# A slots' table in three pieces, row scatters placed otherwise, and a second scatter semaphore

## The chip, the cores and the metric

The kernel runs on one core of one Trainium2 chip. The metric is the device time of one execution, in microseconds (us). Before the change it was 403.06 us, the median of three runs that lie between 399.54 and 404.37 us.

## The reference

One layer of gated cross attention and one of a mixture of experts, on 64 x 64 = 4096 tokens of width 128 (`x`) and as many context rows (`ctx`):

```python
x = x + tanh(g_xattn) * cross_attention(ctx, layernorm(x))     # 16 heads of 8, within each of 64 sequences of 64
xf = layernorm(x)
gates = sigmoid(xf @ Wg)                                       # 8 experts
vals, idx = top_k(gates, 2); vals = vals / vals.sum(-1)
shared = (silu(xf @ Ws1) * (xf @ Ws3)) @ Ws2                   # every token
routed = sum over the token's 2 experts e of  w_e * ((silu(xf @ We1[e]) * (xf @ We3[e])) @ We2[e])
x = x + tanh(g_ffn) * (shared + routed) / 3
```

Everything is float32. Products of the second layer are made of a high and a low part of each operand (three matmuls for one).

## The kernel before, in words

**Attention.** The tokens are 32 tiles of 128. Steps t = -3 to 37 each do another stage of several tiles: scores of tile t, its softmax and output one and two steps later, then for tile t - 4 the factor of the second norm (`rstd2`, on POOL, L732) and the normed rows (`c_sb`, VectorE, L1137), for tile t - 5 their transpose (TensorE, L1377), its high part (`xT_hi`, ScalarE) and low part (`xT_lo`, POOL, L737), for tile t - 6 the gates' logits. From t = 32 (`NT`) on no scores are left: the steps 32 to 37 drain the pipeline.

**Routing and scatter.** The tiles are routed in four groups of eight. VectorE finds both experts of each token (`routing`), TensorE ranks the tokens within their experts, VectorE turns the ranks into row numbers (`places`, semaphore `pos_ready`). POOL then writes each tile's rows twice into the table `expert_rows` in HBM, once for each pick (`scatter`, L683): two indirect DMAs a tile, 64 in all. Tiles 0 to 13 go one a step; 14 to 19 in the steps 32 to 37, both picks at the end of the step's work on POOL; 20 to 31 behind the steps. Tiles 24 to 31 are the late group. All scatters add 16 to the semaphore `scattered`; the late ones start when all early ones have landed (`MOST`).

**Expert units.** Then come 35 units: five of the shared expert (512 tokens each, chunks 0 to 4), 27 of slots, and three more of the shared expert. A slot is a block of rows of one expert. Slots 0 to 6 (units 5 to 11) are the first 256 rows of experts 0 to 6, and need only early rows unless an expert has few of them (`need`). Slots 7 to 25 are found from the counts of the tokens: which expert, from which row, as `slot_table` works out on VectorE (`slot_e`, `slot_at`, then `slot_w` and `slot_row` for SP; semaphore `slots_ready`). They need all rows. In unit n TensorE turns the rows of the slot raised in unit n + 1 (`turn_rows`, L1449), does the up products of the units raised now (L1409 to L1411), turns the sums of unit n - 1 (L1460) and does the down products of unit n (L1435 to L1437). Unit 3 turns the slots 0 and 1, unit 4 slot 2, and so on to slot 7 in unit 9. ScalarE takes silu (L874), the high part of the products (L881), sums and rows. VectorE, in unit n: what the unit has of routing, places, table or one part of `shares` (units 2 to 6), then `low_rows` of the turned slot (low part of the rows L1208, and `y_at` L1210, which adds to `rows_lo`), then the products (L1183), the sums of the unit before (L1219 or L1224), and the products' low parts (L1190).

**SP** issues in this order, each waiting for its semaphores: rows of slots 0 to 3 (L553), after `need_ready` and all early scatters; after `slots_ready` the weights of the first three found slots (L565, two DMAs each); rows of slots 4 and 5 (each when the buffer's earlier slot has passed `low_rows`); weights of the fourth; then rows and weights in turn.

The order of every engine is written out in the program; only semaphores join them.

Of the kernel before, what the change touches and what calls it, by code (L numbers as in the profile page):

```python
# [29 lines left out]
def gated_attention_and_experts(nc, x, ctx_in, g_xattn, g_ffn, ln1_g, ln1_b, ln2_g, ln2_b,  # L30
# [54 lines left out]
    MOST = 16 * 2 * LATE_FROM  # L85
    ALL = 16 * 2 * NT
# [13 lines left out]
    with ExitStack() as stack:  # L100
# [203 lines left out]
        scattered = sem("scattered")  # L304
        first_totals = sem("first_totals")
# [179 lines left out]
        def scatter_tiles(t):  # L485

            if 18 <= t < NT:
                return range(t - 18, t - 17)
            return {NT: [14], NT + 1: [15], NT + 2: [16], NT + 3: [17], NT + 4: [18], NT + 5: [19]}.get(t, [])
# [14 lines left out]
        def _(sp):  # L504
# [35 lines left out]
            def load_rows(s):  # L540
# [3 lines left out]
                if d is None:  # L544
                    landed = sp.value_load(need[0:1, e:e + 1], min_val=MOST, max_val=ALL)
                    sp.wait_ge(scattered, landed)
                else:
                    sp.wait_ge(scattered, ALL)
# [20 lines left out]
            for s in range(XBUF):  # L569
                load_rows(s)  # L570
# [4 lines left out]
            for s in range(XBUF, XBUF + 2):  # L575
                load_rows(s)
# [31 lines left out]
        def _(pool):  # L608
# [66 lines left out]
            def scatter(i):  # L675
# [4 lines left out]
                if i == LATE_FROM:  # L680
                    pool.wait_ge(scattered, MOST)
                for k in range(2):
                    pool.indirect_dma_start(out=xs, out_offset=bass.IndirectOffsetOnAxis(pos[:, k, i:i + 1], 0),  # L683
                                            in_=c_sb[:, i, :], in_offset=None).then_inc(scattered, 16)
# [32 lines left out]
            def step(t, b):  # L717
# [12 lines left out]
                if within(i):  # L730
                    pool.wait_ge(var2_done, i + 1)
                    pool.tensor_tensor(rstd2[:, b:b + 1], var2_eps[:, b:b + 1], minus_half[:, 0, 0:1],  # L732
                                       ALU.pow).then_inc(scale2_ready, 1)
                i = t - 5
# [5 lines left out]
                if within(i) and not scatter_tiles(t):  # L740
# [14 lines left out]
                for i in scatter_tiles(t):  # L755
                    scatter(i)
# [10 lines left out]
            def unit(n):  # L767
                if n == TAIL_UNIT:
                    for i in range(20, 24):
# [157 lines left out]
        def _(dve):  # L927
# [98 lines left out]
            def slot_table():  # L1026

                def over(v, shape, axis):
                    return v.unsqueeze(axis).broadcast_to(shape)
                dve.wait_ge(totals_ready, 1)  # L1030
                everyone = [P, 2, E, JMAX]
                then(dve.tensor_tensor(cmp_j[:, :, :, :],
                                       p_totals.unsqueeze(1).unsqueeze(3).broadcast_to(everyone), more_than[:, :, :, :],
                                       ALU.is_gt))
# [17 lines left out]
                                              in1=before_it[:, 0, :], op0=ALU.min, op1=ALU.add))  # L1052
                shape = [P, DYN, STARTS]
# [3 lines left out]
                then(dve.tensor_reduce(slot_e[:, :], weighed[:, :, :], AX_X, ALU.add))  # L1057
# [461 lines left out]
```

## Time and profile before

| what | us |
|---|---|
| median of three runs | 403.06 |
| the profiled execution, as timed | 403.95 |
| its span | 402.2 |
| TensorE busy (matmuls) | 333.4 |
| VectorE busy | 323.7 |
| ScalarE busy | 249.6 |
| POOL busy | 264.7 |
| POOL busy with the 64 row scatters (L683) | 64.9 |
| mean of one row scatter | 1.014 |
| steps of the attention, about | 0 to 228 |
| units, then the combination of the sums | 228 to 402 |

The span runs from the first to the last instruction; the timed value is 1.75 us above it. PE is TensorE, PEld its weight loads, DVE VectorE, ACT ScalarE, POOL GpSimd, SP the queue that issues DMAs. TensorE's matmuls are pipelined and overlap in the rows, so starts say more than durations there. In a chain of waits a row is a stretch in which the thing named was what the end waited for. L553 stands for a line of the kernel before.

### The profile page before, as it was taken

How to read it: one execution, taken by the hardware profiler on the slowest of the kernel's cores; microseconds unless marked ns; L12 is line 12 of the kernel's file. 1: busy time of each engine (PE TensorE's matmuls, PEld its weight loads, DVE VectorE, ACT ScalarE, POOL GpSimd, SP SyncE). 2: the span in 40 equal slices, each digit the busy share in tenths (PEclk: the TensorE clock that was granted, in tenths of full speed). 3: DMA queues.
4: the chain of work that ended last, by engine and by line, in shares of the span. 5: the costliest groups of instructions: out<-in, count | busy, mean ns of one | idle time of the engine just before them, and what ended most of it. 6: DMA issues, size and time to landing. Idle time of an engine off the chain costs nothing.

```text
span 402.2 us, 10850 instructions
## 1 busy us (share of the span) xinstructions
PE 333.4 (83%) x3758; PEld 260.1 (65%) x3758; DVE 323.7 (80%) x864; ACT 249.6 (62%) x592; POOL 264.7 (66%) x372
## 2 busy tenths in 40 slices
PE   0599999999979999899985687998999999888800
PEld 0266667666747777677765465897888888777600
DVE  3378999889998999999998297898677777765667
ACT  1256788888865877567755433666666666555680
POOL 3384686768745798688775876776477777777200
PEclk9999999999997999699998596999999999999965
DMA  3969299991100000001010113855677766741747
GB/s 85 296 200 402 76 383 389 398 358 45 42 2 2 17 28 28 17 23 35 23 33 19 45 52 86 310 168 159 191 248 264 243 237 235 273 172 51 255 183 209
DMA packets 40468, 63.13 MB, mean 157 GB/s; under 512 B 5888, under 2 KB 25216, under 8 KB 40416
## 3 DMA queue, kind: packets, MB, share of 16 engines
q1 hardware_dynamic: 34288, 52.81, 38.0%
q0 software_dynamic: 4544, 9.38, 7.1%
q8 instruction: 30, 0.49, 0.5%
q10 hardware_dynamic: 1584, 0.27, 0.4%
q14 instruction: 22, 0.18, 0.1%
HBM read 17.39 MB, written 30.11 MB: 118 GB/s over the span
## 4 chain that ended last, share of the span: by engine, by line
PE 50%; POOL 12%; DVE 12%; issue 12%; ACT 10%; DMA 3%; DVEq 0%; SPq 0%; ACTq 0%; POOLq 0%
POOL expert_rows L683 9%; PE ps L1350 6%; PE ps L1409 5%; PE ps L1411 5%; PE ps L1410 5%; PE ps L1301 4%; PE ps L1339 3%; PE ps L1369 2%; ACT c_sb L919 2%; PE ps L1360 2%; PE ps L1437 2%; PE ps L1436 2%; PE ps L1435 2%; DVE row_max L1117 2%; PE ps L1460 2%
## 5 line engine op out<-in xcount | busy, mean ns | idle before, releaser
L683 POOL DMA_INDIRECT expert_rows<-c_sb,pos x64 | 64.9, 1014 | 18.8 <-issue 16.6
L1183 DVE TENSOR_TENSOR prob<-ps,probT 128x512 f32<-128x512 f32 x55 | 37.5, 690 | 26.8 <-ACT probT L874 13.2
L874 ACT ACTIVATE probT<-ps 128x512 f32<-128x512 f32 x55 | 32.6, 599 | 32.6 <-PE ps L1411 25.4
L725 POOL TENSOR_TENSOR k_mask<-k_st,head_mask 128x512 f32<-128x512 f32 x32 | 33.6, 1049 | 27.8 <-ACT k_st L838 27.6
L1117 DVE TENSOR_REDUCE row_max<-ps 128x16 f32<-128x1024 f32 x32 | 39.1, 1222 | 13.4 <-PE ps L1301 13.1
L1301 PE MATMUL ps<-k_mask,qT 32*64 32x256 f32 x512 | 44.7, 420 | 5.3 <-DVE prob L1123 4.5
L763 POOL DMA_INDIRECT token_sums<-probT,y_at x38 | 38.0, 1000 | 16.4 <-issue 10.4
L763 POOL DMA_INDIRECT token_sums<-prob,y_at x40 | 40.1, 1002 | 13.3 <-issue 11.3
L881 ACT ACTIVATE h_hi<-prob 128x512 fp32r<-128x512 f32 x55 | 34.4, 629 | 21.4 <-DVE prob L1183 21.4
L846 ACT ACTIVATE probT<-ps 128x512 f32<-128x512 f32 x64 | 35.1, 595 | 9.1 <-PE ps L1350 9.0
L1123 DVE TENSOR_TENSOR prob<-ps,row_max 128x1024 f32<-128x1024 f32 x32 | 39.2, 1224 | 1.1
L1190 DVE TENSOR_TENSOR h_lo<-prob,h_hi 128x512 fp32r<-128x512 f32 x55 | 36.1, 690 | 3.6 <-ACT h_hi L881 3.3
L808 ACT ACTIVATE prob<-prob 128x1024 f32<-128x1024 f32 x32 | 33.8, 1057 | 6.5 <-DVE prob L1123 6.4
L1350 PE MATMUL ps<-ident,prob 128*128 128x128 f32 x256 | 35.9, 287 | 0.0
L1350 PEld LDWEIGHTS ps<-ident,prob 128*128 128x128 f32 x256 | 31.5, 150 | 0.0
L1160 DVE RECIPROCAL inv_sum<-ps 128x128 f32<-128x128 f32 x32 | 30.3, 946 | 0.7 <-PE ps L1386 0.7
L1409 PE MATMUL ps<-xT_hi,w_hi 128*128 128x512 f32 (+1 forms) x64 | 24.5, 383 | 5.4 <-DVE prob L1183 4.1
L737 POOL TENSOR_TENSOR xT_lo<-xT_f,xT_hi 128x128 fp32r<-128x128 f32 x32 | 15.1, 471 | 18.4 <-ACT xT_f L861 18.4
L1409 PE MATMUL ps<-xT_hi,wbuf_hi 128*128 128x512 f32 (+1 forms) x60 | 21.9, 365 | 2.2 <-issue 2.2
L1301 PEld LDWEIGHTS ps<-k_mask,qT 32*64 32x64 f32 x512 | 13.9, 136 | 14.7 <-issue 9.9
L1411 PE MATMUL ps<-xT_hi,w_lo 128*128 128x512 f32 (+1 forms) x64 | 23.2, 363 | 0.0
L1410 PE MATMUL ps<-xT_lo,w_hi 128*128 128x512 f32 (+1 forms) x64 | 23.2, 362 | 0.0
(207 smaller groups left out, 971.5 us busy)
## 6 DMA issues: line engine op xcount, KB each, us to landing
expert_rows<-zeros SPq DMA_DIRECT2D x35, 520.0 KB, 5.6
wbuf_hi<-w_hi SPq DMA_DIRECT2D x15, 384.0 KB, 2.7
wbuf_lo<-w_lo SPq DMA_DIRECT2D x15, 384.0 KB, 3.3
c_sb<-expert_rows SPq DMA_DIRECT2D x12, 260.0 KB, 2.9
w_raw<-in_L_ffn_We_dram SPq DMA_DIRECT2D x24, 128.0 KB, 4.6
c_sb<-token_sums SPq DMA_DIRECT2D x8, 256.0 KB, 4.3
xT_lo<-token_sums SPq DMA_DIRECT2D x8, 256.0 KB, 5.1
out_dram<-x_sb SPq DMA_DIRECT2D x8, 256.0 KB, 2.4
```

The lines of the kernel that those rows point to most:

```text
L683: pool.indirect_dma_start(out=xs, out_offset=bass.IndirectOffsetOnAxis(pos[:, k, i:i + 1], 0), in_=c_sb[:, i, :], in_offset=None).then_inc ...
L763: pool.indirect_dma_start(out=ys, out_offset=bass.IndirectOffsetOnAxis(y_at[:, s, k:k + 1], 0), in_=yrows(s)[:, k * D:(k + 1) * D], in_off ...
L846: act.activation(probT[:, m, pairs, :].rearrange("p h q -> p (h q)"), p_pT[:, half, :], ACT.Copy).then_inc(probT_done, 1)
L1117: dve.tensor_reduce(row_max[:, b, :], p_s, AX_X, ALU.max).then_inc(max_done, 1)
L1123: dve.tensor_tensor(prob[:, b, :, :], p_s, row_max[:, b, :].unsqueeze(2).broadcast_to([P, HEADS, L]), ALU.subtract).then_inc(s_shifted, 1)
L1183: dve.tensor_tensor(h[:, q % 2, :], ps[:, up_bank(q, 1), :], act_g[:, q % 2, :], ALU.mult).then_inc(h_done, 1)
L1190: dve.tensor_tensor(h_lo[:, q % 4, :], h[:, q % 2, :], h_hi[:, q % 4, :].bitcast(F32), ALU.subtract).then_inc(low_done, 1)
L1301: last = pe.matmul(ps[o, 2 + g, HG * L * part:HG * L * (part + 1)], qT[c, b, o], k_mask[c, b, s, :, :].rearrange("p h k -> p (h k)"), star ...
L1350: last = pe.transpose(ps[:, 4 + half, (hp % 4) * P:(hp % 4 + 1) * P], flat[:, hp * P:(hp + 1) * P], ident[:, :])
L1409: pe.matmul(o, w_up(n, False, which, f), xT_hi[:, c, 0:w], start=True, stop=False)
L1410: pe.matmul(o, w_up(n, False, which, f), xT_lo[:, c, 0:w], start=False, stop=False)
L1411: last = pe.matmul(o, w_up(n, True, which, f), xT_hi[:, c, 0:w], start=False, stop=True)
```

## The change

Four things. First, VectorE's `slot_table` becomes four functions: `take_totals` (the comparison that reads the counts from PSUM; it stays in unit 1 and now releases `turn_rows` of slot 0), `slot_starts` (unit 2), `slot_experts` and `slot_rows` (both unit 3). The five parts of `shares` move from units 2 to 6 to units 4 to 8. Second, in the steps from 32 on a tile's first pick goes out ahead of that step's `xT_lo`, its second pick at the step's end; tiles 14, 15 and 16 go in the steps 32, 33 and 35, tiles 17 to 23 behind the steps. Third, the late scatters signal a semaphore of their own, `scattered_late`, together with the very first scatter (so that a slot with enough early rows has something constant to wait for); they no longer wait for the early ones to land. Fourth, SP loads the rows of six slots, not four, before it waits for the table and loads weights.

```diff
-    MOST = 16 * 2 * LATE_FROM
-    ALL = 16 * 2 * NT
+    MOST = 16 * (2 * LATE_FROM - 1)
+    SENT_ONE = 16
+    LATE = SENT_ONE + 16 * 2 * (NT - LATE_FROM)
...
-            return {NT: [14], NT + 1: [15], NT + 2: [16], NT + 3: [17], NT + 4: [18], NT + 5: [19]}.get(t, [])
+            return {NT: [14], NT + 1: [15], NT + 3: [16]}.get(t, [])
...
-                    landed = sp.value_load(need[0:1, e:e + 1], min_val=MOST, max_val=ALL)
-                    sp.wait_ge(scattered, landed)
+                    landed = sp.value_load(need[0:1, e:e + 1], min_val=SENT_ONE, max_val=LATE)
+                    sp.wait_ge(scattered_late, landed)
                 else:
-                    sp.wait_ge(scattered, ALL)
+                    sp.wait_ge(scattered_late, LATE)
...
             sp.wait_ge(scattered, MOST)
-            for s in range(XBUF):
+            for s in range(XBUF + 2):
                 load_rows(s)
             sp.wait_ge(w_split, SPLITS)
             sp.wait_ge(slots_ready, 1)
             for d in range(OWN):
                 load_weights(d)
-            for s in range(XBUF, XBUF + 2):
-                load_rows(s)
...
-            def scatter(i):
+            def scatter(i, picks=(0, 1)):
...
-                if i == LATE_FROM:
-                    pool.wait_ge(scattered, MOST)
-                for k in range(2):
+                if i == GROUPS[1][0]:
+                    pool.wait_ge(scattered_late, SENT_ONE)
+                for k in picks:
                     pool.indirect_dma_start(out=xs, out_offset=bass.IndirectOffsetOnAxis(pos[:, k, i:i + 1], 0),
-                                            in_=c_sb[:, i, :], in_offset=None).then_inc(scattered, 16)
+                                            in_=c_sb[:, i, :], in_offset=None).then_inc(
+                                                scattered_late if i >= LATE_FROM or i == k == 0 else scattered, 16)
...
+                drain = isinstance(t, int) and t >= NT
+                if drain:
+                    for i in scatter_tiles(t):
+                        scatter(i, (0,))
...
-                if within(i) and not scatter_tiles(t):
+                if within(i) and not drain and not scatter_tiles(t):
                     pool.wait_ge(xn2_ready, i + 1)
...
-                    scatter(i)
+                    scatter(i, (1,) if drain else (0, 1))
...
                 if n == TAIL_UNIT:
-                    for i in range(20, 24):
+                    for i in range(17, 24):
                         scatter(i)
...
-            def slot_table():
+            def take_totals():
...
+                dve.tensor_tensor(cmp_j[:, :, :, :], p_totals.unsqueeze(1).unsqueeze(3).broadcast_to(everyone),
+                                  more_than[:, :, :, :], ALU.is_gt).then_inc(totals_taken, 1)
...
                     places(NG - 1)
-                    slot_table()
-                if TAIL_UNIT + 2 <= n < TAIL_UNIT + 7:
-                    shares(n - TAIL_UNIT - 2)
+                    take_totals()
+                if n == TAIL_UNIT + 2:
+                    slot_starts()
+                if n == TAIL_UNIT + 3:
+                    slot_experts()
+                    slot_rows()
+                if TAIL_UNIT + 4 <= n < TAIL_UNIT + 9:
+                    shares(n - TAIL_UNIT - 4)
...
                 else:
-                    pe.wait_ge(slots_ready, 1)
+                    pe.wait_ge(totals_taken, 1)
```

How it moves instructions, first on POOL in the steps 32 to 37. Before, from rstd of tile 29 (step 33) on to the tail (the last row counts the scatters in a row):

```order
L737 TENSOR_TENSOR xT_lo<-xT_f,xT_hi 128x128
L683 DMA expert_rows<-c_sb,pos 35840x130 x2
L732 TENSOR_TENSOR rstd<-var_eps,minus_half 128x1
L737 TENSOR_TENSOR xT_lo<-xT_f,xT_hi 128x128
L683 DMA expert_rows<-c_sb,pos 35840x130 x2
L732 TENSOR_TENSOR rstd<-var_eps,minus_half 128x1
L737 TENSOR_TENSOR xT_lo<-xT_f,xT_hi 128x128
L683 DMA expert_rows<-c_sb,pos 35840x130 x2
L737 TENSOR_TENSOR xT_lo<-xT_f,xT_hi 128x128
L683 DMA expert_rows<-c_sb,pos 35840x130 x28
L763 DMA token_sums<-prob,y_at 22016x128 x4
```

In the changed kernel, from the same point on:

```order
L684 DMA expert_rows<-c_sb,pos 35840x130
L743 TENSOR_TENSOR xT_lo<-xT_f,xT_hi 128x128
L684 DMA expert_rows<-c_sb,pos 35840x130
L734 TENSOR_TENSOR rstd<-var_eps,minus_half 128x1
L743 TENSOR_TENSOR xT_lo<-xT_f,xT_hi 128x128
L734 TENSOR_TENSOR rstd<-var_eps,minus_half 128x1
L684 DMA expert_rows<-c_sb,pos 35840x130
L743 TENSOR_TENSOR xT_lo<-xT_f,xT_hi 128x128
L684 DMA expert_rows<-c_sb,pos 35840x130
L743 TENSOR_TENSOR xT_lo<-xT_f,xT_hi 128x128
L684 DMA expert_rows<-c_sb,pos 35840x130 x30
L769 DMA token_sums<-prob,y_at 22016x128 x4
```

Of a step's two scatters one now stands ahead of `xT_lo`. Step 34 has none, and 30 instead of 28 stand behind the last `xT_lo` (four of the 28 belonged to the steps 36 and 37).

On VectorE, in units 1 and 2. Before, from the last rows of the table in unit 1 to the first part of `shares` in unit 2 (between them unit 1's products, sums and low parts):

```order
L1059 TENSOR_REDUCE slot_at<-norm 128x19
L1060 TENSOR_SCALAR slot_w<-slot_e 128x19
L1061 TENSOR_SCALAR slot_late<-slot_e 128x19
L1062 SCALAR_TENSOR_TENSOR slot_at<-place_at,slot_at 128x19
L1064 TENSOR_SCALAR slot_row<-slot_at 128x19
L1183 TENSOR_TENSOR prob<-ps,probT 128x512 x2
L1219 SCALAR_TENSOR_TENSOR x_sb<-ps,gate,x_sb 128x512
L1190 TENSOR_TENSOR h_lo<-prob,h_hi 128x512 x2
L1006 RECIPROCAL top<-top 128x32
```

In the changed kernel, from the places of unit 1 (`pos`) to the table's first reductions in unit 2:

```order
L1007 CAST pos<-place_of 128x2x8
L1036 TENSOR_TENSOR gate_tmp<-ps,more_than 128x128
L1200 TENSOR_TENSOR prob<-ps,probT 128x512 x2
L1236 SCALAR_TENSOR_TENSOR x_sb<-ps,gate,x_sb 128x512
L1207 TENSOR_TENSOR h_lo<-prob,h_hi 128x512 x2
L1045 TENSOR_REDUCE blocks_of<-gate_tmp 128x16
L1046 TENSOR_TENSOR blocks_of<-blocks_of 128x8
L1048 TENSOR_TENSOR gate_tmp<-earlier,blocks_of 128x144
```

One operation of the table is left ahead of unit 1's products; ten follow them in unit 2 and nine more stand in unit 3 ahead of slot 0's `low_rows`.

On SP, in the changed kernel, where the rows of the slots 4 and 5 now precede the first weights (TENSOR_LOAD and the ISA rows behind it read a value):

```order
L548 TENSOR_LOAD need
L548 ISA x2
L556 DMA c_sb<-expert_rows 128x260
L548 TENSOR_LOAD need
L548 ISA x2
L556 DMA c_sb<-expert_rows 128x260
L562 TENSOR_LOAD slot_w
L562 ISA x2
L568 ISA
L568 DMA wbuf_hi<-w_hi 128x768
```

Before, the six rows of the slots 4 and 5 stood behind the third pair of weights.

## Rows read from the trace of the kernel before

**Rows 1.** The chain of waits in 205 to 290 us: start, us, what ended last.

```profile
229.50 0.99 POOL expert_rows L683
...
243.46 2.33 DMA expert_rows<-c_sb,pos
...
246.55 0.96 POOL expert_rows L683
...
267.05 2.30 DMA expert_rows<-c_sb,pos
...
269.52 2.69 DMA c_sb<-expert_rows
...
272.25 0.66 PE ps L1449 x4
```

**Rows 2.** Timeline of TensorE: start, us, engine, line, operation [idle before, releaser].

```profile
244.03 0.76 PE L1409 MATMUL ps<-xT_hi,w_hi 128*128 128x512 f32 x1 [4.15 <-DVE prob L1183]
...
251.21 0.38 PE L1449 MATMUL ps<-ident,c_sb 128*128 128x128 f32 x2
...
254.27 0.41 PE L1449 MATMUL ps<-ident,c_sb 128*128 128x128 f32 x2
...
269.39 0.38 PE L1449 MATMUL ps<-ident,c_sb 128*128 128x128 f32 x2
```

**Rows 3.** Stretches: length, busy of each engine (count), TensorE's granted clock, DMA share, GB/s.

```profile
228.00:232.30 4.30, 4.30 (x11) 3.43 (x12) 2.18 (x10) 3.39 (x4) 3.50 (x5) 0.50 0.14 46
...
244.00:249.50 5.50, 5.47 (x14) 4.23 (x15) 3.70 (x8) 2.23 (x4) 2.75 (x4) 0.50 0.22 58
...
264.00:272.20 8.20, 8.18 (x69) 7.86 (x67) 7.20 (x21) 5.33 (x12) 6.63 (x6) 1.00 0.48 150
...
285.00:345.00 60.00, 60.00 (x332) 50.58 (x330) 47.56 (x100) 39.38 (x73) 42.52 (x43) 1.00 0.70 241
```

**Rows 4.** Timeline of POOL, last attention steps.

```profile
218.74 0.63 POOL L737 TENSOR_TENSOR xT_lo<-xT_f,xT_hi 128x128 fp32r<-128x128 f32 x1 [1.80 <-ACT xT_f L861]
...
225.37 0.58 POOL L732 TENSOR_TENSOR rstd<-var_eps,minus_half 128x1 f32<-128x1 f32 x1
...
228.87 0.47 POOL L737 TENSOR_TENSOR xT_lo<-xT_f,xT_hi 128x128 fp32r<-128x128 f32 x1
```

**Rows 5.** Timeline of VectorE, 271 to 273 us.

```profile
271.74 0.15 DVE L1210 SCALAR_TENSOR_TENSOR y_at<-second,nowhere 128x2 int32<-128x2 f32 x1
```

**Rows 6.** Timeline of SP's queue, 246 to 265 us, and landing times of its row loads.

```profile
247.07 3.22 SPq L553 DMA_DIRECT2D c_sb<-expert_rows  x4
...
251.17 0.58 SPq L565 DMA_DIRECT2D wbuf_hi<-w_hi  x1
...
258.44 1.77 SPq L553 DMA_DIRECT2D c_sb<-expert_rows  x2
...
260.99 0.50 SPq L565 DMA_DIRECT2D xT_hi<-w_hi  x1
...
261.61 1.76 SPq L565 DMA_DIRECT2D xT_lo<-w_lo  x1
...
264.03 0.34 SPq L553 DMA_DIRECT2D c_sb<-expert_rows  x1
...
DMA to landing us min/median/max: 2.2/2.7/4.1
```

**Rows 7.** Stretches of VectorE's slots' table and of four parts of the shares.

```profile
237.56:243.19 5.63, 2.33 (x13) 1.59 (x11) 5.08 (x19) 0.60 (x1) 4.37 (x5) 0.95 0.14 47
...
246.26:247.04 0.78, 0.78 (x3) 0.64 (x2) 0.75 (x4) 0.07 (x1) 0.49 (x1) 0.50 0.00 0
...
252.68:253.56 0.88, 0.88 (x6) 0.72 (x5) 0.78 (x5) 0.00 (x0) 0.58 (x2) 1.00 1.00 395
...
258.74:259.29 0.55, 0.55 (x7) 0.55 (x6) 0.48 (x5) 0.14 (x1) 0.55 (x1) 1.00 1.04 391
...
262.83:263.35 0.52, 0.52 (x8) 0.52 (x6) 0.48 (x5) 0.21 (x1) 0.52 (x1) 1.00 0.80 273
```

More of the change, by code:

```diff
@@ L304, in gated_attention_and_experts @@
         scattered = sem("scattered")
+        scattered_late = sem("scattered_late")
+        totals_taken = sem("totals_taken")
         first_totals = sem("first_totals")
@@ L1024, in shares, with over, slot_starts @@
                     dve.tensor_tensor(top2[:, :], share_tmp[:, 2, :], share_tmp[:, 3, :], ALU.add).then_inc(shares_ready, 1)
-            def slot_table():
-                def over(v, shape, axis):
-                    return v.unsqueeze(axis).broadcast_to(shape)
+            def take_totals():
                 dve.wait_ge(totals_ready, 1)
                 everyone = [P, 2, E, JMAX]
-                then(dve.tensor_tensor(cmp_j[:, :, :, :],
-                                       p_totals.unsqueeze(1).unsqueeze(3).broadcast_to(everyone), more_than[:, :, :, :],
-                                       ALU.is_gt))
+                dve.tensor_tensor(cmp_j[:, :, :, :], p_totals.unsqueeze(1).unsqueeze(3).broadcast_to(everyone),
+                                  more_than[:, :, :, :], ALU.is_gt).then_inc(totals_taken, 1)
+            def over(v, shape, axis):
+                return v.unsqueeze(axis).broadcast_to(shape)
+            def slot_starts():
+                dve.wait_ge(totals_taken, 1)
                 then(dve.tensor_reduce(blocks_of[:, :, :], cmp_j[:, :, :, :], AX_X, ALU.add))
@@ L1052, in slot_table, with slot_experts @@
                                               in1=before_it[:, 0, :], op0=ALU.min, op1=ALU.add))
+            def slot_experts():
                 shape = [P, DYN, STARTS]
@@ L1057, in slot_table, with slot_rows @@
                 then(dve.tensor_reduce(slot_e[:, :], weighed[:, :, :], AX_X, ALU.add))
+            def slot_rows():
+                shape = [P, DYN, STARTS]
                 then(dve.tensor_tensor(weighed[:, :, :], started[:, :, :], over(key_step[:, :], shape, 1), ALU.mult))
@@ L1069, in needs @@
                 then(dve.tensor_tensor(few[:, :], p_totals, more_than[:, 1, :, 0], ALU.is_lt))
-                dve.tensor_scalar(need[:, :], few[:, :], float(ALL - MOST), float(MOST), ALU.mult,
+                dve.tensor_scalar(need[:, :], few[:, :], float(LATE - SENT_ONE), float(SENT_ONE), ALU.mult,
                                   ALU.add).then_inc(need_ready, 1)
```

## The prediction

> **What bounds the kernel now.** The chain of waits over the drain of the attention and the first expert units comes first [rows 1]. It runs almost wholly over POOL: row scatters back to back from 229.50 us, the last early one issued at 243.46, the late ones from 246.55 to 267.05, each group followed by its landing; then the load of slot 7's rows (2.69 us) and TensorE's transpose of them at 272.25. Twelve scatters lie between 229.50 and 243.46, so one takes (243.46 - 229.50) / 11 = 1.27 us. Sixteen late ones took (267.05 - 246.55) / 15 = 1.37 us each, with other transfers beside them.
>
> POOL's chain is not alone. TensorE's rows [rows 2] show it waiting 4.15 us up to 244.03, while VectorE makes the slots' table; it turns slot 0's rows at 251.21, slot 1's at 254.27, slot 6's at 269.39. In 264 to 272.2 us it is busy 8.18 of 8.20 us [rows 3], so it was at work up to slot 7's turn and hardly stood there. **Two chains arrive together**: POOL's scatters, and TensorE's own work since 244.03. A gain needs both shortened. From 285 us on TensorE is busy 60.00 of 60.00 us [rows 3], so a shift at slot 7 is carried whole to the end.
>
> The granted clock is the third thing: 0.50 in 228.0 to 232.3 and in 244.0 to 249.5 (the lower level, 1.2 GHz), after stretches in which TensorE stood or did little, and 1.00 in 264 to 272.2, where VectorE is busy 7.20 of 8.20 us.
>
> **The drain.** Today POOL takes rstd of the last tile at 225.37, without an idle moment before it, behind both scatters of a tile [rows 4]. The change puts one scatter before xT_lo and one behind, skips a tile at step 34 and moves tiles 17 to 19 behind the steps. Two scatters of 1.27 us less put rstd at 222.8, and everything that hangs on the last logits (routing of the last tiles, units 0 and 1) comes about 2.4 us earlier.
>
> POOL's own work is the same: 14 + 16 scatters in the tail instead of 12 + 16, and two fewer in the steps. The last xT_lo is taken at 228.87 today [rows 4]; two scatters (2.5 us) less put it at about 226.4, the tail begins at 226.9, and the last early scatter is issued at 226.9 + 13 x 1.27 = 243.4, against 243.46. POOL's waits for xT in the drain, 1.80 us for the largest [rows 4], I expect only to change places, since the scatters put into them were POOL's cover later on; if that one went, all below would come 1.8 us earlier (rival 1). **So the early rows land as before**, and the first row load still goes out at 247.07 [rows 6]; it lands 2.2 to 4.1 us later, by the fastest, since the engines are little used then, at 249.3.
>
> **The late signal.** Late scatters no longer wait for the early ones. They start at 243.4 + 1.27 = 244.7 instead of 246.55: POOL's chain is 1.8 us shorter, slot 7's rows are in at 272.2 - 1.8 = 270.4. The bounds are 0, if they run as slowly as the engines allow behind the row loads, and 1.8 + 1.5 = 3.3, if all ran at 1.27.
>
> Here a rule bears. Beside the loads of rows and weights a scatter cost 1.37 us instead of 1.27. By the Trainium skill (DMA: Bandwidth & Descriptors, "Issuing engines are not separate DMA queues") transfers of SP and GpSimd interleave on the same 16 engines, so an earlier start might buy nothing; the sum would then lose the 1.8 us, where the rows of this trace lose only 0.1 per scatter.
>
> **The table in three pieces.** It costs 5.6 us on VectorE after its first comparison [rows 7], which stays in unit 1. The rest follows the products of units 1 and 2, so TensorE's 4.15 us wait goes and units 1 and 2 end 2.4 + 4.1 us earlier or so; at full clock unit 2 also costs less. TensorE would be at slot 0's rows at about 242.5. **They are not there before 249.3.** The new wait is 7 us, and it is what takes the old one's place. Unit 3 begins 251.21 - 249.35 = 1.9 us earlier, no more.
>
> It also begins cold. After the 4.15 us wait the clock was at its lower level for 5.5 us, after the drain for 4.3 [rows 3]. Slot 0's transpose and twelve matmuls take 254.27 - 251.21 = 3.06 us at full clock. With 4.3 us at half, 2.15 of them are done when it rises, the rest ends at 249.35 + 4.3 + 0.9 = 254.55; with 5.5 at half, at 255.15. Slot 1's turn thus comes 0.3 to 0.9 us later than today; I take 0.6. No row shows a wait of 7 us before slot 0; both ends are the rows of the two waits that end cold.
>
> **Shares move by two units**, from 2 to 6 into 4 to 8. Their first four parts take 0.78, 0.88, 0.55 and 0.52 us [rows 7]; the fifth, two operations where the fourth has four, is taken at half of it, 0.25. Unit 4 gets 0.78 for 0.55, unit 5 0.88 for 0.52, unit 6 0.55 for 0.25, units 7 and 8 0.52 and 0.25 for nothing: 0.23 + 0.36 + 0.30 + 0.52 + 0.25 = 1.66 us more in the units between slot 1 and slot 7. VectorE has little room there: after slot 6's products come their remainders, the share, then xT_lo and y_at, and y_at ends at 271.74 + 0.15 [rows 5], while TensorE's last matmuls end at 272.2. In 264 to 272.2 VectorE idles 1.0 us in three units, and its product, ScalarE's h_hi and its own remainder form a ring which a share in between lengthens. Absorbed is 0 to 1.66; I take 0.4, the small gaps in front of the products, since y_at is nearly due.
>
> So y_at is late by 0.6 + 1.66 - 0.4 = 1.86, at 273.75, and TensorE turns slot 7 at 273.85 to 273.95: **+1.7 us** against 272.25. POOL's chain, at 270.4, does not decide.
>
> Here the trace and a rule differ. The Trainium skill (Perfetto Trace Analysis, "Identifying the Most-Contended Engine") takes the most occupied engine for the bound; by it the shares are free beside a TensorE at 8.18 of 8.20, and the sum is that of the second rival.
>
> **Smaller edits.** The removed wait of POOL for xn2 in the drain hid behind its next own wait: 0. Sixteen more on another semaphore costs no instruction. SP loads six slots before the first weights. The sixth waits for slot 1's y_at, now near 256.2; before, the first weights went at 251.17. They are needed only in unit 10, after 275, so their own 5 us are covered. Slot 6's load stands behind them all: today 264.03 - 251.17 - (260.99 - 258.44) = 10.3 us after the first weights with the pair of row loads taken out [rows 6]. So it goes at 256.2 + 0.9 + 10.3 = 267.4, lands 2.7 later at 270.1, and is wanted at 269.39 + 1.6 = 271.0. Covered, by 0.9 us.
>
> **The sum** against the profiled execution's 403.95 us: +1.7 = 405.65, between +0.4 (shares free) and +2.4 (0.9 cold, nothing absorbed). That execution lay 0.9 above the median 403.06. Against the median the forecast is **404.8 us**, its own range 403.5 to 405.5.
>
> **Rivals.**
> 1. *Faster: the clock does not fall, POOL decides.* If TensorE keeps or soon regains 2.4 GHz, slot 7 is turned when its rows land: -1.8, 401.3. For it: the tail is a POOL chain by the rows, and POOL's 1.80 us wait may yet close. Against: the clock was at its lower level behind the 4.15 us wait. It decides if the cold stretch is under 1 us and the shares are absorbed. Extra speed of the scatters gives down to -3.3, 399.8. Chance 0.24.
> 2. *The shares are hidden.* Then only the cold start is left: 272.0 + 0.6 = 272.6, +0.4, 403.5. For it: the 1.0 us idle of VectorE; against: y_at is done only 0.3 us before the end of TensorE's last matmuls. Chance 0.25.
> 3. *Slower: slot 6's rows come late.* SP is held by slot 1 and four weight pairs stand ahead. If its load goes after 271.0 - 2.7 = 268.3, that is 0.9 us beyond my time, TensorE waits. The pair at 261.61 held SP 1.76 instead of some 0.5 us; were the three others held so too, the load would go 3.7 later, land at 273.8, and TensorE lose 2.8 more: +4.5, 407.6. More likely is a third of the 2.8, 405.7. Chance 0.15.
> 4. *The change does not do what it says*: TensorE still waits for VectorE in unit 2. Unit 3 is reached by 249.3 all the same, so this gives the forecast and counts with it.
>
> The forecast has 0.34; 0.02 is left for what is outside.
>
> **How the numbers follow.** The likeliest is 404.8. The range takes in rivals 1 and 2 down to 400.2 (leaving out the scatters' best case), and rival 3 up to 407.6. The three runs spread over 399.54 to 404.37, more than any of these steps, so the edges are no narrower. All cases lie within 2% of 403.06, that is 8.1 us, which is about what a measurement of this kernel tells from no change: 0.97 within, 0.02 faster, 0.01 slower.
>
> **What would show it.** Right: TensorE idle for 6 to 8 us before slot 0's transpose, with the releaser a load of expert_rows; the first load issued at 247 +- 0.5; granted clock 0.50 for 4 to 6 us behind; late scatters without a gap at 244.7; slot 7 loaded by 268 and turned at 273.9, waiting for y_at and not for a load. Wrong: a first load well before 246, since then POOL's waits in the drain did shrink and both chains shorten; a clock of 1.00 in unit 3; a pitch of TensorE in units 5 to 8 as before, which says that the shares were free.

## The result, and the profile after

| | before | changed |
|---|---|---|
| median, us | 402.13 (4 runs, 399.54 to 404.37) | 407.14 (4 runs, 405.64 to 407.28) |
| profiled execution, timed / span | 403.95 / 402.2 | 405.64 / 403.9 |

The ratio of the times is 1.011, 95% interval 1.007 to 1.014: about 4.3 us slower, by an estimate that is not the quotient of the two medians (1.012). The forecast was 404.8 us with a range of 400.2 to 407.6. The time lies inside that range, near its upper edge, and above the 403.5 to 405.5 given for the likeliest case alone. A second measurement, in a later series (e5 below), gave 405.17 against 402.47, 1.0069 (1.0049 to 1.0089): 2.7 us.

**A common zero.** In the profiles of all kernels here the attention's last subtraction of the row maxima (VectorE, `prob<-ps,row_max`) starts between 204.9 and 208.3 us, and not in step with any edit: 208.26 before, 207.12 changed, 207.70 in a second profile of the same changed kernel. That spread of 3.4 us would drown the steps behind it. So this start is called A, and the tables give times behind A. From A to the span's end it is 193.94 us before and 196.78 changed: **+2.84**. (Spans are given to 0.1 us, so these lengths hold to 0.05.)

The timeline of TensorE of the changed kernel, its transposes of the rows of slots 0 to 7 (start, us, engine, line, operation [idle before, releaser]), answers to [rows 2]:

```profile
249.11 0.69 PE L1471 MATMUL ps<-ident,c_sb 128*128 128x128 f32 x2 [8.13 <-DMA c_sb<-expert_rows]
...
254.71 0.40 PE L1471 MATMUL ps<-ident,c_sb 128*128 128x128 f32 x2
...
265.17 0.41 PE L1471 MATMUL ps<-ident,c_sb 128*128 128x128 f32 x2 [0.48 <-DVE y_at L1227]
...
268.20 0.41 PE L1471 MATMUL ps<-ident,c_sb 128*128 128x128 f32 x2 [0.26 <-DVE y_at L1227]
...
271.26 0.41 PE L1471 MATMUL ps<-ident,c_sb 128*128 128x128 f32 x2 [0.25 <-DVE y_at L1227]
...
273.94 0.63 PE L1471 MATMUL ps<-ident,c_sb 128*128 128x128 f32 x4
```

The wait of 4.15 us for the table is gone, and one of 8.13 us for the first load of rows has come, as the prediction said. Slot 1 is turned 5.60 us after slot 0 (3.06 before). The slots 4, 5 and 6 each wait for `y_at`, VectorE's last work on the slot before; slot 7 waits for nothing. Stretches of the changed kernel (length, busy of PE, PEld, DVE, ACT, POOL, then granted clock, DMA share, GB/s) answer to [rows 3]:

```profile
250.00:255.00 5.00, 5.00 (x15) 3.81 (x14) 0.63 (x3) 0.22 (x1) 3.78 (x5) 0.53 0.46 131
264.00:273.00 9.00, 8.00 (x65) 7.46 (x65) 8.05 (x27) 4.91 (x12) 3.15 (x4) 1.00 0.83 281
285.00:345.00 60.00, 60.00 (x324) 50.26 (x323) 47.30 (x98) 39.34 (x73) 42.51 (x44) 1.00 0.70 238
```

The clock behind the wait is at its lower level, 1.2 GHz (0.50 until about 254.7 us). In 264 to 273 us VectorE is now busy 8.05 of 9.00 us and TensorE 1.00 us idle, where it idled 0.02 before. From 285 us on TensorE is without a gap, as before, so what is lost by slot 7 stays lost. The chain of waits in the same stretch (start, us, what ended last) answers to [rows 1]:

```profile
236.23 0.96 POOL expert_rows L684
...
237.49 1.19 POOL expert_rows L684
...
242.78 2.82 DMA expert_rows<-c_sb,pos
...
246.89 2.18 DMA c_sb<-expert_rows
...
249.11 0.69 PE ps L1471 x2
```

Before, the chain stayed with POOL's late scatters up to slot 7's load. It leaves POOL now at the last *early* scatter, and is TensorE's own from 249.11 on. Behind A:

| | before | changed | forecast of the step | measured |
|---|---|---|---|---|
| first tail scatter | 21.24 | 18.48 | -2.6 | -2.76 |
| last early scatter issued | 35.20 | 35.66 | 0 | **+0.46** |
| first load of rows issued | 38.81 | 39.77 | 0 | **+0.96** |
| slot 0 turned | 42.95 | 41.99 | -1.9 | -0.96 |
| slot 0 to slot 1 | 3.06 | 5.60 | 5.2 to 5.8 | 5.60 |
| slot 1 to slot 7 | 17.98 | 19.23 | +1.26 | +1.25 |
| slot 7 turned | 63.99 | 66.82 | +1.7 | +2.83 |
| last late scatter issued | 58.79 | 56.47 | -1.8 | -2.32 |
| slot 7 turned to the end | 129.95 | 129.96 | 0 | +0.01 |

Slot 0 is turned 2.22 us behind the issue of its load, 4.14 before: TensorE is there in time, which is worth 1.92. So the loss by slot 7 is made of 0.96 (first load) - 1.92 + 2.54 (clock) + 1.25 (shares and `y_at`) = 2.83 us.

### The profile page after: what moved, and what is told of

Its sections match the earlier page's. It is cut to its first block, busy times and chain, and to the rows that moved or that the text cites. A ratio compares the mean times of both kernels' runs of the same rounds, so it can differ in the third digit from the quotient of the medians.

```text
span 403.9 us, 10849 instructions
## 1 busy us (share of the span) xinstructions
PE 331.8 (82%) x3758; PEld 258.2 (64%) x3758; DVE 324.1 (80%) x864; ACT 249.5 (62%) x592; POOL 263.9 (65%) x372
## 4 chain that ended last, share of the span: by engine, by line
PE 53%; DVE 15%; issue 10%; ACT 10%; POOL 8%; DMA 2%; SPq 0%; DVEq 0%; ACTq 0%; POOLq 0%
PE ps L1372 6%; PE ps L1431 6%; PE ps L1433 5%; PE ps L1432 5%; PE ps L1323 5%; POOL expert_rows L684 4%; PE ps L1361 3%; PE ps L1391 2%; ACT c_sb L925 2%; PE ps L1459 2%; PE ps L1458 2%; PE ps L1457 2%; PE ps L1482 2%; PE ps L1382 2%; PE ps L1471 2%
## 5 line engine op out<-in xcount | busy, mean ns | idle before, releaser
L1323 PE MATMUL ps<-k_mask,qT 32*64 32x256 f32 x512 | 45.6, 427 | 5.3 <-DVE prob L1140 4.5
L751 POOL TENSOR_TENSOR w_lo<-w_raw,w_hi 128x256 fp32r<-128x256 f32 x27 | 19.1, 730 | 6.0 <-DVE c_sb L1154 6.0
```

What stands on the lines that cost most here:

```text
L1323: last = pe.matmul(ps[o, 2 + g, HG * L * part:HG * L * (part + 1)], qT[c, b, o], k_mask[c, b, s, :, :].rearrange("p h k -> p (h k)"), star ...
```

## The experiments

Four theories were to be told apart. **Shares**: VectorE's shares in units 4 to 8 lengthen the ring of products and cost over 1 us. **Cold start**: the 8 us wait costs about 2.5 us of clock behind it. **POOL decides**, so neither matters. **Late signal**: late scatters following at once keep the early ones' landing back. Every kernel is the changed kernel with the edit shown, unless said otherwise; the kernels of one series share the times of the kernel before: e1 to e4 402.56 us, e5 to e8 402.47, e9 to e12 402.53.

**e1, shares back in units 2 to 6.**

```diff
-                if TAIL_UNIT + 4 <= n < TAIL_UNIT + 9:
-                    shares(n - TAIL_UNIT - 4)
+                if TAIL_UNIT + 2 <= n < TAIL_UNIT + 7:
+                    shares(n - TAIL_UNIT - 2)
```

> The changed kernel with the shares back in units 2 to 6. Theory of the forecast (VectorE decides in units 5 to 8): slot 7's turn comes 1.0 to 1.4 us earlier after slot 1's turn (19.1 us between them in the changed kernel, 18.0 in the kernel before), TensorE's waits for y_at before slots 4, 5 and 6 (0.48, 0.26, 0.25 us) go, and the whole is 1.0 to 1.4 us faster than the changed kernel. Rival (the busiest engine decides, shares are free beside TensorE): 0 us. In both the kernel stays slower than before by the cold start.

Measured 404.70 us, 1.0060 (1.0035 to 1.0084). A to end is 195.19, 1.59 less than changed; all waits for `y_at` are gone. TensorE's timeline, slot 6:

```profile
269.91 0.44 PE L1471 MATMUL ps<-ident,c_sb 128*128 128x128 f32 x2 [0.63 <-DMA c_sb<-expert_rows]
```

Slot 1 to slot 7 took 18.47 (19.23), although 0.63 of waiting for slot 6's load had come in, the mechanism of the third rival. Without it the shares were worth 1.39, against the 1.26 of the sum. The other 0.84 of e1's lead lies between slots 0 and 1 (4.76 against 5.60), where the clock rose about 2 us sooner; the shares do not explain that, and nothing here does. By the Trainium skill (Perfetto Trace Analysis, "Identifying the Most-Contended Engine") the engine with the highest occupancy is to be optimized first. In 264 to 272.2 us that was TensorE, with matmuls 8.18 and weight loads 7.86 of 8.20 us, against VectorE's 7.20 [rows 3]. The prediction drew from it, for its second rival, that the shares would be free; this trace does not agree, as they cost over 1 us.

**e2, TensorE kept busy.** 34 matmuls are added ahead of slot 0's transpose, on operands at hand, into a PSUM bank that is overwritten afterwards.

```diff
+    WARM = 34
...
+                if n == 3:
+                    pe.wait_ge(totals_taken, 1)
+                    for _ in range(WARM):
+                        pe.matmul(ps[:, 7, :], w_hi[:, 0:P], xT_hi[:, 4, :], start=True, stop=True)
```

> The changed kernel with 34 matmuls of 512 columns added to TensorE ahead of slot 0's transpose in unit 3; their result is overwritten. At 0.216 us each they fill 7.3 of the 8.1 us in which it waits for slot 0's rows. Theory: the wait's length is set by the rows, so slot 0 is turned at the same time, but the granted clock behind it is 1.00 and not 0.53, and slot 1 is turned about 3.1 us after slot 0 instead of 5.8: 2.0 to 2.7 us faster than the changed kernel. Rival 1: the cold matmuls are no loss because VectorE's queue decides from unit 4 on, under 0.7 us. Rival 2: late rows decide as soon as TensorE is faster; slot 7 is turned when its rows land, some 3 us earlier than now at best, so it would not bind.

Measured 404.49 us, 1.0032 (1.0008 to 1.0055). TensorE's timeline, slots 0 and 1:

```profile
249.82 0.38 PE L1472 MATMUL ps<-ident,c_sb 128*128 128x128 f32 x2
...
252.80 0.38 PE L1472 MATMUL ps<-ident,c_sb 128*128 128x128 f32 x2
```

The stretch around them, columns as above:

```profile
249.00:255.00 6.00, 6.00 (x33) 4.93 (x32) 1.88 (x7) 1.85 (x5) 4.48 (x6) 1.00 0.53 136
```

2.98 us from slot 0 to slot 1 instead of 5.60, at a clock of 1.00: the cold start costs 2.6 us at its place. But slot 7 comes 2.1 earlier only: the 34 matmuls took 7.72 us (0.227 each, not 0.216) and outlasted the wait. Slot 0's rows had landed at 41.49 behind A and were turned at 42.57, 0.58 later than in the changed kernel. The end is 1.0 earlier, where 2.0 to 2.7 were expected. The other 1.1 goes far behind slot 7: at 357.91 us TensorE idles 1.67 us where the changed kernel idles 0.62, and the trace names no releaser.

**e3, one more shared unit ahead of the slots.**

```diff
-    AHEAD = 5
+    AHEAD = 6
```

> The changed kernel with six shared units ahead of the slots instead of five (AHEAD = 6), two behind them. One unit of about 4.6 us on TensorE moves into the 8.1 us wait for slot 0's rows. Theory: the rows' landing is a fixed date, so the wait shrinks to about 3.5 us, the clock may stay up (another 2 us), and the end comes 4.6 to 6.7 us earlier than in the changed kernel, so also below the kernel before. Rival: the three units behind the slots cover the stores and loads of the token sums at the end, and what the front gains is given back there: 0 us, with an idle TensorE or ScalarE waiting for the sums longer at the end.

Measured 402.02 us, 0.9982 (0.9950 to 1.0014). TensorE's timeline, slot 0:

```profile
250.33 0.69 PE L1471 MATMUL ps<-ident,c_sb 128*128 128x128 f32 x2 [4.16 <-DMA c_sb<-expert_rows]
```

The unit fills half of the wait with work that otherwise stands at the end; A to end is 4.13 shorter than changed, a little less than the 4.6 to 6.7 expected. The half that is left is as cold as the whole: 5.31 us to slot 1.

**e4, the table in pieces and nothing else**, made from the kernel before: `take_totals`, `slot_starts`, `slot_experts` and `slot_rows` as in the change, shares in units 2 to 6, scatters, semaphore and SP as before.

> The kernel before with the table in three pieces only; scatters, semaphore, loads and shares as before. Theory: TensorE's 4.15 us wait in unit 2 goes and comes back ahead of slot 0's transpose (249.3 us) as a wait of about 4 us, with the lower clock behind it: slot 1 is turned within 0.9 us of before, late rows decide slot 7's turn at 272.3, and the total is that of the kernel before, 0 to +0.7 us. Rival (the 4.15 us wait was what the kernel lost): 2 us faster than before. If it is slower by over 1.5 us, the table's split alone explains the measured loss.

Measured 403.05 us, 1.0014 (0.9993 to 1.0034): no change. TensorE's timeline, slots 0 and 7:

```profile
246.73 0.69 PE L1466 MATMUL ps<-ident,c_sb 128*128 128x128 f32 x2 [5.12 <-DMA c_sb<-expert_rows]
...
269.34 0.66 PE L1466 MATMUL ps<-ident,c_sb 128*128 128x128 f32 x4 [0.26 <-DMA c_sb<-expert_rows]
```

The wait of 4.15 us ahead of unit 2 became one of 5.12 ahead of slot 0. Here the first load stood nearly where it does before (39.02 against 38.81), and slot 7 (63.82) was again held by its load, behind POOL's last scatter (58.64).

**e5, the changed kernel again**, with no edit, in another series.

> The changed kernel itself, a second time, so that the others of this group stand beside it on the same chip. Its first measurement was 1.0107 times the kernel before; its profile was only 2.8 us (0.7%) longer from the last attention step on. Theory: the loss lies wholly behind that step, so the ratio comes out at 1.007 to 1.011. Rival: the attention steps are slower too, and the profile's length up to the last attention step (207.1 us, against 208.3 before) would then not repeat.

Measured 405.17 us, 1.0069 (1.0049 to 1.0089); first load 39.92, slot 7 67.23, A to end 197.00. The late first load is no accident of one profile.

**e6, both costs taken away**: e2's matmuls, and the shares in units 14 to 18.

```diff
-                if TAIL_UNIT + 4 <= n < TAIL_UNIT + 9:
-                    shares(n - TAIL_UNIT - 4)
+                if TAIL_UNIT + 14 <= n < TAIL_UNIT + 19:
+                    shares(n - TAIL_UNIT - 14)
```

> The changed kernel with both suspected costs taken away: 34 added matmuls keep TensorE at work ahead of slot 0's rows, and the shares move to units 14 to 18, where VectorE has room. Theory: cold start and shares are independent terms of 2.0 and 1.1 to 1.6 us, so slot 7 is turned as soon as the row loads allow, about 63 us behind the last attention step instead of 66.8, and the whole is 2.5 to 3.5 us faster than the changed kernel, about the kernel before. SP's order now decides: slot 6's load, issued behind the weights, is waited for by 0.5 to 1.5 us. Rival: something else lies below, and it stays over 1.5 us above the kernel before.

Measured 403.01 us, 1.0013 (0.9987 to 1.0039): 2.2 less than e5, and 1.7 less from A to the end, where 2.5 to 3.5 were expected. Slots 0 to 6 are turned 0.2 to 0.7 us earlier than in the kernel before. Then slot 7 waits, in TensorE's timeline:

```profile
272.59 0.66 PE L1472 MATMUL ps<-ident,c_sb 128*128 128x128 f32 x4 [1.59 <-DMA c_sb<-expert_rows]
```

The chain of waits ahead of it has the landing of the last late scatter and slot 7's load:

```profile
264.35 5.01 DMA expert_rows<-c_sb,pos
...
269.52 3.02 DMA c_sb<-expert_rows
```

The 3 us behind that scatter's issue:

```profile
264.35:267.35 3.00, 3.00 (x28) 2.97 (x27) 2.39 (x8) 2.18 (x5) 1.92 (x2) 1.00 0.98 330
```

POOL issued its last late scatter 1.75 earlier behind A than before, and its rows landed 5.01 us later, where it took 2.30 [rows 1]. The earlier start was given back in the landing, with the DMA engines busy 0.98 of the time.

**e7, two more shared units ahead** (`AHEAD = 7`), with the shares in units 14 to 18.

> The changed kernel with seven shared units ahead of the slots (one behind) and the shares in units 14 to 18. Two units of 4.6 us fill the 8.1 us wait. Theory: no wait before slot 0, no cold start, slot 7 turned 64 to 65 us behind the last attention step; 5 to 7 us faster than the changed kernel. Rival: with six units ahead the end was already a chain of token sums' scatters on POOL, back to back from 340 to 373 us; if that chain decides, it gains at most what the slots start earlier, 2 us more than with six units, so 4 to 6 us over the changed kernel; and with one unit left behind the slots it may lose 1 to 3 of them.

Measured 403.46 us, 1.0029 (1.0006 to 1.0052). There is no wait ahead of slot 0 and no cold stretch behind it (2.99 us to slot 1), as expected. But A to end is 193.70, only 3.1 less than changed, where 5 to 7 us were expected: a miss. The chain of waits at the end shows what took it:

```profile
368.95 1.16 POOL token_sums L769
...
372.94 2.26 DMA token_sums<-prob,y_at
...
375.33 2.65 DMA c_sb<-token_sums
...
378.00 6.24 ACT c_sb L925 x21
```

With one shared unit left behind the slots, the last slots' sums, their scatters and their landing have nothing beside them, and the combination waits for them, the rival of the expectation. Work moved to the front is cover taken from the end.

**e8, the table alone with two more shared units ahead**: e4 with `AHEAD = 7` and the shares in units 14 to 18.

> As the run before it, seven shared units ahead and shares in 14 to 18, but of the change only the table in three pieces: scatters, semaphore and loads as in the kernel before. It tells what the spaced scatters and the late semaphore are worth once TensorE no longer waits for early rows. Theory: the drain's last logits come 2.8 us later and TensorE, busy throughout, carries that on to the slots: 1.5 to 3 us slower than the run before it. Rival: the end is set by POOL's chain of scatters and token sums, whose length the change hardly touches: within 1 us.

Measured 405.88 us, 1.0081 (1.0056 to 1.0106). Slot 0 is turned at 47.19 against 45.17 in e7, slot 7 at 67.82 against 65.82. With the wait for rows gone the tail's scatters and the drain do matter: what e8 leaves out of the change is worth 2.0 us at the slots, 0.5 at the end of the profile and 2.4 in the times. Why the times differ by more than the profiles is open.

**e9, one unit ahead, shares late, SP's order as before.**

```diff
-    AHEAD = 5
+    AHEAD = 6
...
-            for s in range(XBUF + 2):
+            for s in range(XBUF):
                 load_rows(s)
...
             for d in range(OWN):
                 load_weights(d)
+            for s in range(XBUF, XBUF + 2):
+                load_rows(s)
...
-                if TAIL_UNIT + 4 <= n < TAIL_UNIT + 9:
-                    shares(n - TAIL_UNIT - 4)
+                if TAIL_UNIT + 14 <= n < TAIL_UNIT + 19:
+                    shares(n - TAIL_UNIT - 14)
```

> The changed kernel with six shared units ahead, the shares in units 14 to 18, and SP's old order (rows of slots 4 and 5 behind the first three weights). Six units ahead alone gave 0.998 of the kernel before, with a wait of 4.2 us before slot 0, cold matmuls behind it and waits for y_at of 0.15 and 0.19 us. Theory: the shares give back 1 us or so of slot 7's turn, SP's order the landing of the late rows; ratio 0.994 to 0.997. Rival: POOL's chain of token sums sets the end with two units behind the slots, and the ratio stays at 0.998.

Measured **400.84 us, 0.9952 (0.9927 to 0.9977)**: faster than the kernel before, and than the changed kernel by its ratio in either series. A to end is 192.57, 1.37 less than before and 4.21 less than changed. e3, with `AHEAD` alone, had 192.65 in its profile, so by the profiles that edit carries nearly all of it: the late shares and SP's order bring slot 7 1.2 earlier (65.44 against 66.68) and the end no earlier. By the times e3 was the same as before and e9 faster, with intervals that overlap (0.9950 to 1.0014, 0.9927 to 0.9977).

**e10, e9 with 16 added matmuls** ahead of slot 0's transpose.

> As the run before it, with 16 matmuls of 512 columns (3.5 us) added ahead of slot 0's transpose, whose result is overwritten. They fill the 4.2 us wait that six units leave. Theory: no cold stretch, another 2 us: ratio 0.989 to 0.993, if POOL's chain of token sums moves with the slots. Rival: that chain or the late rows' landing holds the end, 0 to 0.5 us.

Measured 400.61 us, 0.9950 (0.9924 to 0.9977): the same as e9. Slot 0 to slot 1 took 3.05 instead of 5.52, as a stretch of e9 shows,

```profile
250.00:255.00 5.00, 5.00 (x15) 3.83 (x15) 0.56 (x3) 0.31 (x1) 3.78 (x5) 0.54 0.80 275
```

and the same stretch of e10:

```profile
250.00:255.00 5.00, 5.00 (x32) 4.30 (x31) 2.52 (x8) 2.54 (x6) 3.83 (x4) 1.00 0.87 301
```

TensorE starts 32 matmuls in it at the full clock, 15 at half. Slot 7 came 0.92 earlier behind A, although the first load of rows went out 1.5 later (41.24 against 39.74), for which nothing here gives a reason. But the end came 0.67 later: ahead of 356.00 us TensorE waits 2.31 us, for `y_at`, and the granted clock behind is 0.50 for 3.4 us, where e9 waits 1.92 at that place and stays at 1.00. In this profile a gain of TensorE no longer reaches the end, and the ratio of 0.989 to 0.993 that was expected did not come.

**e11, e6 with SP's order as before.**

> Five units ahead, 34 added matmuls, shares in 14 to 18, and SP's old order. With the new order the last late scatter, issued at 264.35, landed only at 269.35 (5.0 us, against 2.3 in the kernel before), among weight loads (the 16 engines busy 0.97 in 261 to 267 us); slot 7 was turned at 272.59 after a wait of 1.59 us. Theory (contention by SP's new order): the old order moves the weights ahead of that, the landing takes 2.3 to 3 us again, and slot 7 is turned 1.5 to 2.5 us earlier; 1 to 2 us faster than with the new order, below the kernel before. Rival (the landing is late because scatters queue behind each other in POOL's queue): no change.

Measured 402.62 us, 1.0004 (0.9986 to 1.0022). TensorE's timeline, slot 7:

```profile
268.56 0.60 PE L1474 MATMUL ps<-ident,c_sb 128*128 128x128 f32 x4
```

The 3 us behind the issue of its last late scatter:

```profile
262.58:265.58 3.00, 3.00 (x28) 2.97 (x27) 2.39 (x8) 2.19 (x5) 1.91 (x2) 1.00 0.42 122
```

Slot 7 waits for nothing and is turned at 63.02 behind A instead of 65.28; the DMA share behind the last late scatter is 0.42, not 0.98. So it was SP's new order that laid the weights over the last scatters: with the sixth slot's rows ahead of them the four pairs of weights are issued 47.87 to 55.89 us behind A, and 43.92 to 54.44 in e11, while the last late scatter goes at 57.04 in both. All fourteen profiles agree: from the last late scatter to the load of slot 7's rows it takes 4.2 to 5.5 us in the eight with the new order, 2.5 to 4.0 in the six with the old one. A to end is 2.23 shorter than in e6; the times differ by 0.4 only, and their intervals overlap.

**e12, late scatters wait for the early ones again.**

```diff
+                if i == LATE_FROM:
+                    pool.wait_ge(scattered, MOST)
```

> The changed kernel with one wait put back: the first late scatter waits until the early ones have landed. In the seven profiles with the late signal and no such wait, the first row load goes out 39.3 to 40.0 us behind the last attention step's subtraction, in the three without the late signal 38.8 to 39.2. Theory: late scatters issued right behind delay the landing of the early ones; with the wait the first load goes out at 38.8 to 39.2, slot 0 is turned 0.6 to 0.9 us earlier, and since late rows do not decide in this kernel (5 units ahead, y_at decides) the whole is 0.5 to 0.9 us faster than the changed kernel. Rival: the delay is that of the early scatters' own issue (28 behind each other), and nothing changes; or the late rows, 2 us later, decide slot 7 and it is slower.

Measured 404.23 us, 1.0051 (1.0027 to 1.0075), with an interval that overlaps that of e5. The first load goes out at 39.79 (39.77 changed), slot 7 is turned at 66.93 (66.82), A to end 196.81 (196.78). TensorE's timeline, slot 0:

```profile
247.86 0.69 PE L1473 MATMUL ps<-ident,c_sb 128*128 128x128 f32 x2 [8.01 <-DMA c_sb<-expert_rows]
```

The theory that the late signal keeps the first rows back fell. The late scatters, 2.0 us later by it (58.47 against 56.47), do not matter either: the signal of their own neither costs nor brings anything in the changed kernel.

## Why the prediction came out as it did

**Right: the wait.** TensorE no longer waits for VectorE; it waits for the first load of rows, 8.13 us where 7 were forecast. e4 shows that the split table does this by itself.

**Missed: "So the early rows land as before".** This step failed. The drain is shorter by what was forecast (first tail scatter -2.76 against -2.6), and 13 pitches lie between it and the last early one. They took 17.18 us, not 16.5: the scatters show 0.96 to 0.99 us, but one 1.44 and one 1.19. With the tail 0.2 earlier than forecast, that is the 0.46 of the last issue. The other 0.5 is the way from that issue to the first load: 4.11 us against 3.61 [rows 1, 6], with a landing of 2.82 instead of 2.33; 0.31 of it is the last early scatter's own time, 1.27 us instead of 0.96. So three long scatters hold 1.02 us together. The trace shows what stands beside them. Timelines of VectorE and of POOL in the changed kernel:

```profile
241.93 1.28 DVE L1207 TENSOR_TENSOR h_lo<-prob,h_hi 128x512 fp32r<-128x512 f32 x2
242.78 1.27 POOL L684 DMA_INDIRECT expert_rows<-c_sb,pos  x1 [0.31 <-issue]
```

The scatter starts while VectorE makes a unit's two `h_lo` (the products' low parts), and ends at 244.05, 0.84 us behind them. The last 30 row scatters of the fourteen profiles are 420; 57 of these took over 1.15 us, and 56 of the 57 started within an `h_lo`. Of the 67 that started 0.23 us or more before the end of one, 65 ended 0.83 to 0.84 us behind that end; the other two had started within 0.03 us of its start, and took 0.96. So a late start within an `h_lo` costs little and an early one up to 0.5 us. In the kernel before, none of the early scatters of the tail was long; with the drain shortened and the scatters placed anew, three started within an `h_lo`, and in the kernels that scatter as before (e4, e8) one did, 1.19 and 1.20 us. These two show 35.36 and 35.38 for the last early scatter; those that scatter as changed, 35.6 to 36.0. e12 shows that it is not the late scatters behind them. No run moved the `h_lo` alone, so that they are the cause is read from these times, not tested. This is nearly all of the difference between +1.7 and the +2.83 of the profile: without the 0.96, slot 7 is 1.87 late, the 1.86 at which the working put `y_at`.

The same reading corrects a price. The prediction found 1.37 us for a late scatter instead of 1.27 and put it to the transfers beside it. Four of the sixteen had taken 1.24 to 1.44 us, each started within an `h_lo`, and that is the whole 0.1 on average. In the changed kernel only one late scatter was long (1.21), and the pitch was 1.28, at a DMA share of 0.54 over the late scatters (0.73 before).

**Missed: slot 7's rows in at 270.4.** The late scatters began only 1.06 earlier behind A, not 1.8, but with the shorter pitch the last one was issued 2.32 earlier. Nothing of it arrived: the load of slot 7's rows went out at 61.71 behind A (61.26 before) and landed at 271.5 us. From the last late scatter to that load it took 5.24 us instead of 2.47, by SP's new order, as e6 and e11 show. It did not decide, since TensorE came at 273.94 only.

**Right: the clock.** From slot 0 to slot 1 it is 5.60, where the two bounds gave 5.2 to 5.8, and slot 1 is 0.62 late beside the first load's 0.96, where 0.6 was taken. e2 confirms cause and size.

**Right: the shares.** +1.26 forecast with 0.4 absorbed, +1.25 measured, 1.39 by e1 without the load wait. VectorE was nearer to deciding than its share of the span shows: the evidence was `y_at` ending 0.3 us before TensorE's last matmuls [rows 5]. Only the place was off: the waits for `y_at` stand ahead of slots 4, 5 and 6, and not ahead of slot 7.

**The rivals.** That the range holds the time owes something to luck: its upper edge of 407.6 was set for the third rival, which did not decide. The first (clock stays, POOL decides) did not come; e6 shows what it would have found, a late landing that takes its gain back. The second (shares hidden) fell with e1. The third, slot 6's rows late because of SP's new order, did not decide: the load went out at 267.03 (267.4 forecast) and was in before TensorE, itself late, asked. Its mechanism is real all the same: 0.63 in e1, 0.30 in e2, 0.35 in e6, as soon as TensorE was earlier. What it had not seen is the larger effect of the same order on the landing of the last scatters. Here the rows of e6 and e11 give the price of an interleaving that the prediction had put at 0.1 us a scatter: the last landing takes 5.01 instead of 2.30, the pitch hardly moves. That transfers issued by SP and by GpSimd share the 16 engines is the rule of the Trainium skill (DMA: Bandwidth & Descriptors, "Issuing engines are not separate DMA queues"); the trace agrees in the landings, 5.01 us at a DMA share of 0.98.

**What is left of the time.** The profile's sum is +2.84 behind A, and the spans differ by 1.7, since A came 1.14 earlier. So it is chance that the profiled execution took 405.64 us, where the sum against the profile had given 405.65, and that slot 7 was turned at 273.94, as forecast: the early A hid 1.14 of the 2.84. The times say +4.3 in the first series and +2.7 in the second, with intervals that overlap. The second agrees with the profile; whether the further 1.6 of the first is more than noise is not shown. The only profile of that series is of the fastest of its four executions (405.64, the others 407.03 to 407.28).

## What to carry to other kernels

Before taking away a wait, look for the arrival behind it that does not move: here the wait for the table stood in front of a wait for rows, and giving the engine an earlier free moment only made it idle longer and start at half clock. What pays is to put work there that stands elsewhere on the same engine (one more shared unit ahead: 4.1 us off the changed kernel's profile), and only as much as the wait holds, since with a second unit part of the gain was given back at the end. And when loads are reordered, look at what they now lie beside: one slot's rows put ahead of the weights moved these over the last scatters, whose landing time doubled. And when work of one engine is moved, look at what the others do at the moment it starts: that three early scatters would start within an `h_lo` of VectorE was in no sum.

## What the runs showed of the hardware that was not expected

- A wait costs twice. Behind one of 8.13 us the granted clock was 0.50 for about 5.6 us, and a 512-column matmul started every 0.43 us instead of 0.23. A wait of 3.71 us (e9) left nearly as much behind it (5.52 us to slot 1, 3.05 without).
- How long the lower clock lasted does not follow from the wait alone: slot 0 to slot 1 took 5.60 after 8.13 us, 4.76 after 7.93 (e1), 4.48 after 5.12 (e4).
- An indirect scatter of 128 rows held POOL for 0.96 us and 0.30 passed to the next, whatever transfers ran beside it. Its landing went from 2.30 us to 5.01 at a DMA share of 0.98.
- A scatter that started within VectorE's `h_lo` (128x512, float32, 0.68 us each) ended 0.83 us behind it or later, in 1.48 us at most (e4); only two that started in its first 0.03 us were as short as others. Of the 420, 74 started within the products before it (`prob`), which read PSUM, and none of these took over 1.15 us.
